# Two-layer metaformer on one core: a streamed norm pass, paired tap products, and expert outputs scattered to the picked rows

**Trace summary.** The page is one execution under the profiler, slowest core; times in us unless marked ns, Lnnn a source line. Parts: engine busy times, 40 slices in busy tenths (PEclk is TensorE's granted clock), DMA queues, the critical chain, the costliest instruction groups (busy, mean ns, idle before and its releaser), DMA issues.

```text
span 10523.6 us, 222312 instructions
## 1 busy us (share of the span) xinstructions
PE 9378.8 (89%) x61880; PEld 5910.4 (56%) x61880; DVE 7612.0 (72%) x17905; ACT 5371.7 (51%) x12978; POOL 2686.8 (26%) x1969
## 2 busy tenths in 40 slices
PE   5979788787879796999999999999999999999999
PEld 2525344343525256775675675675675665665765
DVE  4968787786969692567767768667668667667667
ACT  2535353434435351456556556556556555555555
POOL 1625354453627260003003003003013013013013
PEclk9989899998989895899999999999999999999999
DMA  1222222223222223201101101101101101101100
GB/s 42 88 69 90 71 88 71 86 73 93 67 80 79 74 88 111 85 15 42 56 15 42 56 16 43 54 19 46 48 20 46 47 23 44 46 24 44 45 27 37
DMA packets 395319, 581.43 MB, mean 55 GB/s; under 512 B 45136, under 2 KB 179808, under 8 KB 393888
## 3 DMA queue, kind: packets, MB, share of 16 engines
q1 hardware_dynamic: 354816, 508.60, 15.6%
q10 hardware_dynamic: 36864, 67.13, 1.7%
q0 software_dynamic: 3328, 2.16, 0.1%
HBM read 273.59 MB, written 236.98 MB: 49 GB/s over the span
## 4 chain that ended last, share of the span: by engine, by line
PE 51%; DVE 3%; issue 2%; DMA 2%; ACT 1%; SPq 0%; DVEq 0%; POOL 0%; POOLq 0%; ACTq 0%
PE duo L1622 15%; PE duo L1487 9%; PE bank L1526 7%; PE bank L1472 5%; PE bank L1610 4%; PE bank L1609 3%; PE bank L1588 2%; PE bank L1444 2%; DMA S_in<-S_dram 1%; PE bank L1571 1%; PE duo L1491 1%; ACT dnc L1679 1%; PE bank L1533 1%; DVE x L2050 1%; PE bank L1453 0%
## 5 line engine op out<-in xcount | busy, mean ns | idle before, releaser
L1756 POOL TENSOR_TENSOR dnc<-dnc 128x1024 f32<-128x1024 f32 x256 | 600.3, 2345 | 5555.9 <-ACT dnc L1736 5555.9
L1622 PE MATMUL duo<-experts,xh 128*128 128x512 f32 x4096 | 1943.8, 613 | 21.0 <-DVE x L2050 10.1
L1736 ACT ACTIVATE dnc<-duo,gate_std 128x128 f32<-128x128 f32 x4096 | 1168.9, 369 | 765.7 <-PE duo L1622 706.5
L1622 PEld LDWEIGHTS duo<-experts,xh 128*128 128x128 f32 x4096 | 735.4, 194 | 863.8 <-issue 586.4
L1844 DVE SCALAR_TENSOR_TENSOR act_in<-act_in 128x532 f32<-128x532 f32 x1024 | 730.1, 713 | 671.2 <-ACT act_in L1663 671.2
L685 PE MATMUL duo<-part_sum,ident 128*128 128x256 f32 x4096 | 1165.4, 388 | 7.3 <-POOL part_sum L893 7.3
L893 POOL TENSOR_TENSOR part_sum<-prod_all 128x512 f32<-128x512 f32 x768 | 1069.6, 1421 | 91.3 <-DVE prod_all L986 54.2
L1487 PE MATMUL duo<-up_mat,upc 128*128 128x266 f32 x4096 | 1085.6, 393 | 4.1
L2050 DVE SCALAR_TENSOR_TENSOR x<-duo,gate_std,x 128x128 f32<-128x128 f32 x3072 | 1060.7, 345 | 24.5
L986 DVE TENSOR_TENSOR prod_all<-bank,xn 128x512 f32<-128x512 f32 x1536 | 983.1, 679 | 87.3 <-PE bank L679 79.6
L1663 ACT ACTIVATE act_in<-duo,bias_g 128x532 f32<-128x532 f32 x1024 | 721.4, 704 | 408.6 <-PE duo L1487 408.6
(11 more groups left out here) (292 smaller groups left out, 16908.3 us busy)
## 6 DMA issues: line engine op xcount, KB each, us to landing
x_res<-in_x SPq DMA_DIRECT2D x384, 256.0 KB, 2.7
x_dram<-x SPq DMA_DIRECT2D x256, 256.0 KB, 2.6
xT_dram<-x1T SPq DMA_DIRECT2D x256, 256.0 KB, 3.0
tok<-x_dram SPq DMA_DIRECT2D x256, 256.0 KB, 2.8
tok<-img SPq DMA_DIRECT2D x128, 512.0 KB, 3.1
out<-res ACTq DMA_DIRECT2D x256, 256.0 KB, 2.0
x_in<-in_x SPq DMA_DIRECT2D x128, 256.0 KB, 2.6
S_dram<-logits SPq DMA_DIRECT2D x16, 2048.0 KB, 16.9
```

The lines of the kernel that those rows point to most:

```text
L1622: mm = t.matmul(exp_ps[q % 2][:, h, :], xh[p][:, q // ROWS, q % ROWS * 128:q % ROWS * 128 + 128], experts[:, 4 * h:4 * h + 4, :].rearrange ...
L1736: ins = a.activation(ya[k][:, q % ROWS, e - DVE_EXPERTS, :], exp_ps[q % 2][:, e // 4, (e % 4) * 128:(e % 4) * 128 + 128], ACT.Copy, scale= ...
L1756: g_.tensor_tensor(ya[k][:, :, 0:2, :], ya[k][:, :, 0:2, :], ya[k][:, :, 2:4, :], ALU.add).then_inc(y_chain, 1)
```

**Starting point.**

| what | value |
|---|---|
| time, median of 3 runs | 10520.65 us (10519.66 to 10529.03) |
| the profiled execution | 10525.64 us, span 10523.6 us |
| first block | from the start to about 4050 us, an image every 489 us |
| experts | about 4050 to 4285 us |
| third block | from about 4285 us, about 780 us an image |
| TensorE busy | 9378.8 us, 89% |
| VectorE busy | 7612.0 us, 72% |
| ScalarE busy | 5371.7 us, 51% |
| GpSimd busy | 2686.8 us, 26% |

**Computes.**

```python
# layer 0
n  = ln_c(x)                                    # over the 128 channels of each pixel
t  = relu(instance_norm(w1 @ n) * gamma + beta) # 16 channels
wgt = w2 @ t + b2                               # 9 taps x 128 channels
x1 = x + sum_over_9_taps(wgt * shift(n))        # 3x3, dilation 2
tok = ln_t(x1.T)                                # 16384 tokens x 128
p  = softmax(tok @ gate_w.T + gate_b, axis=tokens)
v, i = top_k(p, 8)                              # for each of 64 experts: 8 tokens
pooled[e] = sum_k v[e,k] * tok[i[e,k]]
out[e] = gelu(pooled[e] @ weight1[e]) @ weight2[e]    # 129x512 and 513x128
x2 = x1.T ; x2[i[e,k]] += v[e,k] * out[e]       # 512 picked rows of 16384
# layer 1
x3 = x2 + filtered_lrelu(ln_c(x2))              # 12-tap up and down filters
y  = x3 + top2_of_8_experts(ln_t(x3))           # dense 128x128 experts
```

**Patch.** First block, normalising: one pass takes each tile through centring, square, variance (a product with `mean_mat`, so every partition has it), root on ScalarE, reciprocal on VectorE and scaling on GpSimd. The reduced channels of four tiles are stored in one tile of `t_all`. This pass for the next image is interleaved with the picking of this one.

First block, main walk: the ReLU and the split into three bf16 parts are done once for four tiles and moved to `stack` by DMA. Two taps are multiplied by one instruction of 1024 columns. GpSimd does all five sums. The expert weights of picked tokens are kept as lists; `xT_dram` has a second copy, `x2_dram`, and there is no dense matrix.

Experts: each product is issued in two halves of 64 columns. GpSimd builds a matrix of which picked entries name the same token; the picked rows are read, increased and scattered back to `x2_dram`, in four rounds.

Third block: rows of `x2_dram` are loaded straight into `img`, for the next image while the experts of this one run.

```diff
+UNIT = (((0, 6), ((0, 0), (0, 1)), 2), ((1, 7), ((1, 0), (1, 1)), 2), ((2, 8), ((0, 0), (0, 1)), 2),
+        ((3,), ((1, 0),), 2), ((4,), ((1, 1),), 3), ((5,), ((0, 0),), 3))
...
# --- first block, TensorE
-                        for q in range(ROWS):
-                            mm = t.matmul(var_ps[p][32 * q:32 * q + 32, :], mean_cols[:],
-                                          square[p][:, q * 128:q * 128 + 128], start=True, stop=True)
+                        t.matmul(var_ps[m % 2][:], mean_mat[:], square[m % 2], start=True, stop=True)\
+                         .then_inc(varied, 1)
...
+                        t.matmul(t_ps[s % 2][32 * q:32 * q + 32, :], w1rep[:, 0:32], inner(m), start=True, stop=True)\
...
-                                return t.matmul(acc_ps[:, at], ident[:], psum_in[k][p2][:, at],
-                                                start=(k == 0), stop=(k == 3))
+                                taps, where, before = UNIT[k]
+                                if k == 0:
+                                    pe.wait_ge(ld_stack[q], (b * QUADS + g + 1) * 64 + 16)
+                                pe.wait_ge(mul_done, done(n * UNITS + k - before))
+                                for tap, (d, h) in zip(taps, where):
+                                    mm = t.matmul(duo[(d + q) % 2][:, h, :], wstack[:, tap, :], stack[q][:],
+                                                  start=True, stop=True)
...
+                                mm = t.matmul(acc_ps[:], ident[:], psum_in[:, q1 % 2, k, :],
+                                              start=(k == 0), stop=(k == 3))
...
+                            unit(0)
+                            unit(1)
+                            add(0)
+                            unit(2)
+                            add(1)
+                            unit(3)
+                            unit(4)
+                            add(2)
+                            unit(5)
+                            add(3)
+                            if there(m2):
...
+                                    mm = t.transpose(xT_ps[:, k * 128:k * 128 + 128],
+                                                     x1[q2 % 2][:, k * 128:k * 128 + 128], ident[:])
...
+                                    for h in range(2):
+                                        mm = t.matmul(raw_ps[64 * h:64 * h + 64, :], gateT[:], x1[h][:],
+                                                      start=True, stop=True)
...
+                        for m in range(TILES + T_LAG):
+                            normalise(b + 1, m)
+                            if 3 <= m < 7:
+                                spread_rstd(b, 4 * (m - 3))
# --- first block, ScalarE
+                            a.activation(inner(m), grid(centre_ps[m % 2][:]), ACT.Copy)
...
+                            a.activation(square[m % 2], centre_ps[m % 2][:], ACT.Square).then_inc(squared, 1)
...
+                            a.activation(std_ring[:, (m - 1) % RING, :], var_ps[(m - 1) % 2][:], ACT.Sqrt, bias=eps6[:])\
+                             .then_inc(std_kept, 1)
...
+                                for k in range(ROWS):
+                                    ins = a.activation(x1T[p3][:, k, :], xT_ps[:, k * 128:k * 128 + 128], ACT.Identity,
+                                                       accum_out=msum4[p3][:, k:k + 1])
# --- first block, GpSimd
+                            g_.tensor_tensor(inner(m), inner(m), grid(std_ring[:, m % RING, :]), ALU.mult)\
+                              .then_inc(scaled, 1)
...
+                            for k in range(3):
+                                pool.wait_ge(mul_done, done(n * UNITS + k))
+                                g_.tensor_tensor(psum_in[:, p, k, :], prod[:, 2 * k, :], prod[:, 2 * k + 1, :], ALU.add)\
+                                  .then_inc(sum_chain, 1)
+                            pool.wait_ge(mul_done, done(n * UNITS + 4))
+                            g_.tensor_tensor(prod[:, 6, :], prod[:, 6, :], prod[:, 7, :], ALU.add).then_inc(sum_chain, 1)
...
+                            g_.tensor_tensor(psum_in[:, p, 3, :], prod[:, 6, :], prod[:, 8, :], ALU.add)\
+                              .then_inc(sum_chain, 1)
# --- first block, VectorE
+                            v.reciprocal(std_ring[:, m % RING, :], std_ring[:, m % RING, :]).then_inc(rstd_ready, 1)
...
+                                        v.tensor_tensor(
+                                            prod[:, 2 * k:2 * k + 2, :].rearrange("p a (h w) -> p a h w", w=W),
+                                            duo[(d + q) % 2][:].rearrange("p a (h w) -> p a h w", w=W),
+                                            xn[:, bass.ds(row, 2 * ROWS), col:col + W]
+                                            .rearrange("p (a h) w -> p a h w", a=2), ALU.mult).then_inc(mul_done, 1)
...
-                        link(v.match_replace(picked[:], find[:, 0:8], logits[:], BIG))
...
-                        link(v.scalar_tensor_tensor(out=logits[:, 0:HALF], in0=picked[:, 0:HALF], scalar=BIG,
-                                                    in1=logits[:, 0:HALF], op0=ALU.is_equal, op1=ALU.mult))
# --- experts
-                                        mm = t.matmul(hid_ps[p][:, c, :], first_w[w][:, c:HID:HC],
...
+                                        for at in range(0, 128, COLS):
+                                            mm = t.matmul(hid_ps[p][at:at + COLS, c, :],
+                                                          first_w[w][:, at * HC + c:(at + COLS) * HC:HC],
+                                                          pooled_e[p][:], start=True, stop=True)
...
+                    for k in range(4):
+                        for b in range(B):
+                            pool.wait_ge(sum_added, b + 1)
+                            g_.indirect_dma_start(x2_dram[:, :],
+                                                  bass.IndirectOffsetOnAxis(ap=idx_u[:, b, k:k + 1], axis=0),
+                                                  picked_x[:, b, k, :], None).then_inc(st_picked, 16)
+
+                        pool.wait_ge(st_picked, 16 * B * (k + 1))
# --- third block
-                                t.matmul(add_ps[h][:], moe_w[h][:], S_in[k][:], start=True, stop=True)\
-                                 .then_inc(add_ready, 1)
...
-                                v.tensor_tensor(x2[u % 2][:], add_ps[u % 2][:], x1_in[u], ALU.add).then_inc(x2_ready, 1)
...
+                        sp.dma_start(img[:, j * OCTET:j * OCTET + OCTET, :],
+                                     x2_dram[bass.ds(b * TOKENS + j * OCTET * W, OCTET * W), :]
+                                     .rearrange("(h w) c -> w h c", w=W)).then_inc(ld_img[j], 16)
...
+                            for q in range(j * OCTET, j * OCTET + OCTET):
+                                ins = v.bn_stats(stat_all[:, q, :], img[:, q, :])
```

More of the change, by code:

```diff
@@ L486, in metaformer_kernel, with wgt, split, row_of @@
             border = nsem("border")
[L488 to L491, removed]
-            def pick(b, n):
[L495 to L505, removed]
+            st_list = nsem("st_list")
+            SPLITS = 6
+            NORMS = 7
+            PICKS = 27
+            SUMS = 5
+            pairs = TILES // 2
+            def pick(b, n):
+                return b * PICKS + n
+            def wgt(n):
+                return n + 2 * CREDIT + 1
+            def split(b, n):
+                return b * SPLITS + n + 1
+            def row_of(m):
+                if isinstance(m, int):
+                    return (m // 2 + pairs * (m % 2)) * ROWS
+                return m
+            def row_at(g, q):
+                return (g * 2 + q // 2 + pairs * (q % 2)) * ROWS
+            def tile_of(ap, b, row):
+                return ap[bass.ds(b, 1), :, bass.ds(row, ROWS), :].rearrange("a c h w -> (a c) h w")
+            def inner(m):
+                at = row_of(m) + PAD
+                return xn[:, at:at + ROWS, PAD:PAD + W]
             def grid(ap):
                 return ap.rearrange("p (h w) -> p h w", h=ROWS)
+            def lagged(g, q, lag):
+                d = q - lag
+                return g + d // 4, d % 4, (g + d // 4) * 4 + d % 4
+            def there(m):
+                return not isinstance(m, int) or 0 <= m < TILES
+            def quads(eng, step):
+                for q in range(4):
+                    step(0, q)
+                settle(eng, passed)
+                with eng.Fori(1, QUADS - 1) as g:
+                    for q in range(4):
+                        step(g, q)
+                for m in range(TILES - 4, TILES + 4):
+                    step(m // 4, m % 4)
             with nc.Block() as block:
@@ new lines, in main, with step @@
+                    def main(b):
+                        for q in range(3):
+                            fill_stack(b, 0, q)
+                        def step(g, q):
+                            g2, q2, m2 = lagged(g, q, 2)
```

(106 more changed lines are left out.)

1143 lines of the change are left out of this document (524 added, 619 removed).

**Effect.** The changed kernel takes 9553.03 us (median of 4 runs, 9550.42 to 9557.35); the kernel before took 10524.84 us beside it.

The account below looks back on a forecast made before the run. TensorE was taken to bound the first block's tiles at 7.8 us. From 10521: minus 335 (tiles), minus 35 (last picking), plus 50 (scattering), minus 215 (third block), about 9985 us; likeliest 9980, range 9740 to 10250.

Parts of the forecast that it names:

- TensorE leads at 7.8 us a tile: First block's tiles: TensorE's products need 7.5 to 8 us, taken as 7.8; 42 us less an image, 335 in all.
- VectorE's own 6.7 us: First block's tiles: VectorE's remaining products, residual add and two sweeps per four tiles take 6.7 us a tile.
- The experts keep their pace: Expert stage: TensorE stays full at half clock with weight loads; two halves of 64 columns load as much as one of 128.
- The normalising hardly changes: First block outside the tiles: the 199 us an image of normalising and picking hardly change; reciprocals of 512 columns cost about 3.5.
- The last picking: Picking after the last image, before the experts: 35 us shorter.
- The way to a slower kernel: Normalising pass: TensorE at half clock adds 66 us an image, about 10850 us with tiles at 9.1; chance of slower 0.05.
- The third block: Rebuilding each image, about 65 us, shrinks to 128 statistics, 36 us; 28 us saved an image, 215 in all.
- 50 for sums and scattering: After the expert products: sums and four serial rounds of scattering add 50 us.

**Why the prediction was wrong.**

The forecast was 9980 us, with a range from 9740; the time was 9553 us. The direction was right and the gain 972 instead of 541 us.

**The main cause of the measured gain.** VectorE, the full engine of the first block's tiles, was relieved of two sums that GpSimd had been slowing down. The tiles gave 590 of 975 us: a tile went from 9.18 to 6.85 us. Before, VectorE was full (97% busy; with one of the f32 products of a tile taken off TensorE the kernel gained only 59 us), and 2.8 us of the 9.18 were two sums made while GpSimd was summing too. Without that collision those sums take 0.68 and 0.69 us. With GpSimd's sums cut from three to one in the kernel before, and VectorE's work untouched, the second sum fell from 1.56 to 0.69 us and the kernel took 10318 us, 222 us less. The change took both sums off VectorE: with them put back into the changed kernel it took 9752 us, 199 us more, at 7.66 us a tile. Pairing the taps is worth 32 us: with the six taps multiplied one by one the changed kernel took 9585 us. Added up, an estimate since they were measured in two different kernels, these three make some 450 of the 590 us; the remainder goes with TensorE's lighter load (no reduced channels in the tile, turns in four records instead of eight, logit products in overlapping halves). That load was not put back by itself, so its share is argued and not shown. It matters for more than the remainder: once GpSimd was eased in the kernel before, TensorE was nearly 100% busy at 8.35 us a tile, so relief of VectorE alone would hardly have gone below that. Taking half of TensorE's partial sums from that kernel too gave another 71 us.

**TensorE leads at 7.8 us a tile: the step that failed.** The forecast priced an f32 product of 512 columns at 1.07 us, which is the recorded length of a product. In a stream the next work starts 0.86 us later, and the two logit products of two tiles overlap on the two halves of the columns, 0.5 us each. Four sums and one logit product so cost 3.9 us, not 5.35, which puts TensorE's own work at about 6.4 us a tile in place of 7.8 (an estimate), and the tile came out at 6.85 us. The forecast took 1.3 us off a tile and the change took 2.3; that 1.0 us a tile is the 255 us by which the tiles were missed. The picture behind it held in part. TensorE's records cover 98% of the tiles, and VectorE waits for the logits, 12.2 us in 160 us. But TensorE does not lead alone: with one partial sum left out of its additions, 0.86 us of its work, a tile gained 0.24 us and the kernel 61, at 9492 us. There GpSimd, to which the forecast had given five sums of about 1.2 us (1.27 measured), was 94% busy and VectorE 93%; which of them stops the gain is open.

**VectorE's own 6.7 us.** The pair at 1.2 us was right (1.217 measured), but the 6.7 us is a sum of recorded lengths too. From start to start VectorE's instructions are shorter than their records, three single products in 1.79 us and three pairs in 3.40, so its work is about 6.2 us a tile (91% of 6.85).

**The experts keep their pace: wrong.** The forecast said that two halves of 64 columns load as much as one of 128. They do, but they overlap: at the same half clock the 64 experts took 140 us, with 62 ns a record of 64 columns, and 227.5 us when the full width was put back, 218 ns a record. This is 86 us of the miss. The Trainium skill, "TensorEngine Tiling (Array Packing)", Key Properties, states that different tiles of the array can load weights and multiply in parallel. By that rule the trace agrees: a half costs 62 ns, far less than half of 218.

**The normalising hardly changes: nearly.** An image's period outside the tiles fell from 183.2 to 174.1 us, 64 us over seven, and the first image began 19 us sooner. The reciprocals cost 3.3 us each, 3.5 had been taken. The last picking became 24 us shorter, not 35. The way to a slower kernel, TensorE at half clock through this pass, did not come: with the granted clock between 0.5 and 1.0 there, the pass was still shorter than before.

**The third block: right in the period, not in its terms.** An image's period fell by 31.7 us where 28 had been forecast (and 28 us for each of eight images is 224, not the 215 in the sum). The statistics were priced by their recorded length: 36 us for 128 of them, where 128 took 24.8 us in one image at 0.275 us recorded. TensorE stands idle meanwhile, and not only for them: 31.8 us pass from its last product of one image to its first of the next. So the period came out near the forecast although one term was 11 us too long; the terms on the other side were not measured apart. The way from the experts to the third block became 28 us longer, 31 forecast (50 for sums and scattering, less the first image's 19).

**The collision.** The forecast saw the two long sums and GpSimd beside them and took both off VectorE, for which the collision needs no price. It matters for what the sums are worth: put back into the changed kernel they cost 199 us, where their lengths beside GpSimd would have made it 490 to 600 (an estimate). The Trainium skill, "SBUF — State Buffer", section "SBUF: two separate sides", says that VectorE and GpSimd contend for a shared port pair when a VectorE instruction has two SBUF inputs and GpSimd reads SBUF. The traces agree in kind: VectorE's products, with one input in PSUM, stay at 0.68 us beside GpSimd, its sums of two SBUF tiles do not, and GpSimd's own sums fell from 1.43 to 1.27 us where VectorE's were gone.

**What to carry to other kernels.**

Price TensorE's instructions by the distance from start to start in a full stretch, not by recorded length, or the sum comes out too long, here by 1.4 us in a tile of 6.85. Where a VectorE instruction takes twice its usual time beside GpSimd (here 1.56 us for 0.69), look whether the two engines sum SBUF tiles in the same microsecond: taking the work off either of them helped here. Small-batch f32 products that mostly load weights gained here from being split over the halves of the array's columns, 140 us for 227.5.

**What the hardware showed that was not expected.**

- Two f32 products of 64 columns each on different halves of the array overlap: 1.01 us for two of 512 moving columns at full clock, where one of 128 columns takes 0.86; and with 8 moving columns at half clock a record of a half takes 62 ns of busy time against 218 at full width.
- A VectorE sum of two SBUF tiles of 512 columns takes 0.68 to 0.69 us alone and, on average, 1.22 and 1.56 us where it runs into GpSimd's sums; GpSimd's takes 1.27 us alone and 1.43 then.
- A reciprocal on VectorE costs more with more columns: 0.953 us for 128 and 3.316 us for 512, 6.2 ns for each further column.
- The recorded length of a short VectorE instruction is not what it costs in a row: 128 statistics, 0.275 us each by their records, take 24.8 us together, 0.194 us each.
